# Odd input tiles loaded from GpSimd's queue, a fourth load buffer, and all output stores on SyncE's queue

## The chip, the cores and the metric

The kernel runs on the eight NeuronCores of one Trainium2 chip. Each core computes 2048 of the 16384 tokens; the cores do not exchange data. The metric is the device time of the slowest core in microseconds. The profile is that of one execution on its slowest core, core 3.

## The reference

One layer on x of shape (2, 8192, 1024): a layer norm, a recurrent branch and a mixture of eight experts (two per token), both added to x.

```python
xn = _layernorm(x)
# recurrent branch: u = xn Wi', sp = xn Ws'
state = tanh(state @ A.T + u_t @ B.T) + sp_t ; y_t = state @ C.T ; out = ys @ Wo.T
# experts
logits = xn @ router_weight; top_vals, top_idx = top_k(logits, 2); w = softmax(top_vals)
gate = minimum(gate, 7); up = clip(up, -7, 7)
act = (up + 1) * gate * sigmoid(1.702 * gate)
out = sum_e w[e] * (act @ down_proj[e])
x = x + branch + experts
```

## The kernel before

A core takes its 2048 tokens and the 128 tokens ahead of them (a warm-up for the recurrence), as 17 tiles of 128 tokens by 1024 features in FP32, 512 KB each. The program is one list of instructions for each engine (`te`, `ve`, `sc`, `gp`, `sy`), filled in the order in which the Python code calls `ve(...)`, `sc(...)`, `dma(...)`. Each engine runs its list in order. Semaphores are the only ties between lists; `dma` (issued at L204 in every case) also waits until the last transfer on its own semaphore has landed.

The stages are:
1. Constants: 18 loads on GpSimd's queue (`gp`), the semaphores of the last 16 alternating between `s_lc` and `s_lc3`, so each waits for the one before the last. Then the first weight blocks of expert 0, also on `gp`: Wg, Wu, Wg, Wu, Wd, Wd.
2. Layer norm, in a loop over rounds `col`. Round `col` emits `emitLoad(col)` and `emitA(col)` (VectorE row sum L397 and its small follow-ups to L406, ScalarE sum of squares L408), `emitB(col-1)` (ScalarE square root L424, VectorE reciprocal L431 and normalization L437 into `xnb`), `emitC(col-3)` (eight TensorE transposes L456, ScalarE copy L462 into `xn_fm`), and from rounds 5 and 6 a router product (`emitR1`, L547 and L555) and a top-2 step (`emitR2`, L567 to L577). In rounds 7, 11, 15, 19 and 20 `emit_usp` makes the projections for the recurrence (L482 to L521).
3. The recurrence (128 steps) with the first expert's gate and up products between its steps; then the other experts. These matmuls (L277, L287, L870) fill most of the time. Weights come by `gp` as TensorE frees their buffers.
4. The end, inside the last block of the last expert: for each of four groups of four tiles the sums are transposed (L795), the residual `xres` (loaded on `gp`) is added (L803), and the tile is stored to `y`. An addition waits until the store of the tile two before has landed.

In the kernel before, the load of an even tile of x is issued by SyncE (`sy`), which does nothing else in that stage, and that of an odd tile by ScalarE (`sc`), in its list between its compute instructions. There are three buffers in `xln`; the load of tile k waits until VectorE and ScalarE are done with tile k-3. The stores of `y` go by SyncE and ScalarE in turn.

Of the kernel before, what the change touches and what calls it, by code (L numbers as in the profile page):

```python
# [5 lines left out]
F32 = mybir.dt.float32  # L6
# [5 lines left out]
DM = 1024  # L12
# [23 lines left out]
def build_nc(debug=False, upto="full", ntc_run=None, skip_big=False):  # L36
# [3 lines left out]
    nc = bass.Bass("TRN2", target_bir_lowering=False)  # L40
# [24 lines left out]
    d_y = nc.dram_tensor("y", [NTOK, DM], F32, kind="ExternalOutput").ap()  # L65
# [19 lines left out]
    with ExitStack() as _es:  # L85
# [27 lines left out]
        son1 = _es.enter_context(nc.sbuf_tensor("son1", [1, 128], BF16))  # L113
        ssel = _es.enter_context(nc.sbuf_tensor("ssel", [NEXP, NEXP * 128], BF16))
        sdm = _es.enter_context(nc.sbuf_tensor("sdm", [128, W], F32))
        xln = _es.enter_context(nc.sbuf_tensor("xln", [128, 3, DM], F32))
        xnb = _es.enter_context(nc.sbuf_tensor("xnb", [128, 3, DM], BF16))
        stat = _es.enter_context(nc.sbuf_tensor("stat", [128, 16], F32))
        lgb = _es.enter_context(nc.sbuf_tensor("lgb", [128, 2, 8], F32))
# [32 lines left out]
        s_te = _es.enter_context(nc.semaphore("s_te"))  # L152
# [6 lines left out]
        if True:  # L159
# [28 lines left out]
            sc = mk("sc", "s_sc", self_wait=True)  # L188
# [5 lines left out]
            def dma(eng_key, sem_name, dst, src, wait=()):  # L194
                for sn, val in wait:
                    assert val <= cnt.get(sn, 0), (sn, val, cnt.get(sn, 0), "dma")
                w = tuple(wait)
                if cnt.get(sem_name, 0) > 0:
                    w = ((sem_name, cnt[sem_name]),) + w
                _inc(sem_name, 16)  # L200
                def op(e, dst=dst, src=src, w=w, sem_name=sem_name):
                    for sn, val in w:
                        e.wait_ge(sems[sn], val)
                    e.dma_start(dst, src).then_inc(sems[sem_name], 16)  # L204
                ops[eng_key].append(op)
                return cnt[sem_name]

            try:
# [16 lines left out]
                x_srcs = [d_xw[t * 128:(t + 1) * 128, :] for t in range(WC)] + \  # L225
                         [d_xm[t * 128:(t + 1) * 128, :] for t in range(NMC)]
                ln_free = {}
                xnb_free = {}
# [146 lines left out]
                lnB = {}  # L375

                def emitLoad(tc):
                    par3 = tc % 3
                    wl = []
                    if tc >= 3:  # L380
                        pv, ps = ln_free[par3]
                        wl = [("s_ve", pv), ("s_sc", ps)]
                    lxsem = "s_lx%d" % (tc % 2)
                    lxv = dma("sy" if tc % 2 == 0 else "sc", lxsem,
                              xln[:, par3], x_srcs[tc], wait=wl)
                    lnA[tc] = (lxsem, lxv)

                def emitA(tc):
                    par = tc % 2
                    par3 = tc % 3  # L390
                    lxsem, lxv = lnA[tc]
                    xl = xln[:, par3]
                    ssum = stat[:, par * 8 + 0: par * 8 + 1]
                    negm = stat[:, par * 8 + 1: par * 8 + 2]
                    bb = stat[:, par * 8 + 5: par * 8 + 6]
                    var = stat[:, par * 8 + 2: par * 8 + 3]
                    ve(lambda e, xl=xl, ssum=ssum: e.reduce_sum(ssum, xl, AX),  # L397
                       wait=[(lxsem, lxv)])
                    ve(lambda e, ssum=ssum, negm=negm:
                       e.tensor_scalar_mul(negm, ssum, -1.0 / DM))  # L400
                    bwl2 = [("s_sc", bb_free[par])] if tc >= 2 else []
                    vb = ve(lambda e, negm=negm, bb=bb:
                            e.scalar_tensor_tensor(bb, negm, -1.0, negm,
                                                   ALU.mult, ALU.mult),
                            wait=bwl2)
                    vb = ve(lambda e, bb=bb: e.tensor_scalar_add(bb, bb, EPS))  # L406
                    s2 = sc(lambda e, xl=xl, var=var:
                            e.activation(otm[:, 0], xl, ACT.Square, accum_out=var),  # L408
                            wait=[(lxsem, lxv)])
                    lnB[tc] = (vb, s2)  # L410

                def emitB(tc):
                    par = tc % 2
                    par3 = tc % 3
                    xl = xln[:, par3]
                    xn = xnb[:, par3]
                    negm = stat[:, par * 8 + 1: par * 8 + 2]
                    var = stat[:, par * 8 + 2: par * 8 + 3]
                    sq_ = stat[:, par * 8 + 3: par * 8 + 4]
                    inv = stat[:, par * 8 + 4: par * 8 + 5]  # L420
                    bb = stat[:, par * 8 + 5: par * 8 + 6]
                    vb, s2 = lnB[tc]
                    s3 = sc(lambda e, var=var, sq_=sq_, bb=bb:
                            e.activation(sq_, var, ACT.Sqrt, bias=bb,  # L424
                                         scale=1.0 / DM),
                            wait=[("s_ve", vb)])
                    bb_free[par] = s3
                    vwl = [("s_sc", s3)]
                    if tc >= 2:
                        vwl.append(("s_sc", inv_free[par]))  # L430
                    v3 = ve(lambda e, inv=inv, sq_=sq_: e.reciprocal(inv, sq_),  # L431
                            wait=vwl)
                    xwl = [("s_ve", v3)]
                    if tc >= 3:
                        xwl.append(("s_te", xnb_free[par3]))
                    v4 = ve(lambda e, xn=xn, xl=xl, negm=negm, inv=inv:
                            e.tensor_scalar(xn, xl, negm, inv, ALU.add, ALU.mult),  # L437
                            wait=xwl)
                    inv_free[par] = cnt["s_sc"]
                    ln_free[par3] = (v4, s2)  # L440
                    lnB[tc] = v4

                def emitC(tc):
# [158 lines left out]
                if PH < 0: raise _Done()  # L602
# [5 lines left out]
                           wait=[("s_ve", cnt["s_ve"])])  # L608
                ve(lambda e, nwb=nwb, wmaxb=wmaxb:
                   e.tensor_scalar(nwb, wmaxb, -1.0, 1.0, ALU.mult, ALU.add),  # L610
                   wait=[("s_sc", s_sig)])
# [5 lines left out]
                for mc in range(NMC):  # L617
# [16 lines left out]
                    else:  # L634
# [5 lines left out]
                        lambda e, mc=mc, tbank=tbank:  # L640
                        e.copy(w_fmb[0:8, mc * 128:(mc + 1) * 128],
                               tbank[0:8, 0:128]),
                        wait=[("s_te", t6)])
                    if mc % 4 == 3:
# [5 lines left out]
                        else:  # L650
# [5 lines left out]
                                wait=bwl)  # L656
# [3 lines left out]
                            wait=[("s_te", m_)])  # L660
# [9 lines left out]
                for s in range(NSTEP):  # L670
                    pump(2)
                    b = s % 2
                    if b == 0:
                        for k in range(2):
# [3 lines left out]
                            wl = []  # L678
                            if k == 0:
                                wl = [("s_ve", ve_d_all),  # L680
                                      ("s_sc", ch_act[s - 1] if s > 0 else cnt["s_sc"])]
# [9 lines left out]
                    else:  # L691
# [6 lines left out]
                            wait=wl)  # L698
# [78 lines left out]
                def emit_final_group(stt):  # L777
                    if stt == 0:
                        for mc_ in range(4):
                            emit_final_load(mc_)  # L780
                    for mc in range(stt * 4, stt * 4 + 4):
                        par = mc % 2
                        par4 = mc % 4
                        fosem = "s_ou%d" % par
                        fxsem, lxv = fxload[mc]
                        bank = pbt[par]
                        tvals = []
                        for hc in range(NDC):
                            wl2 = []
                            if hc == 0:  # L790
                                wl2 = [("s_ve", acc_add[(NDC - 1, stt)])]
                                wl2.append(("s_ve", fin_add.get(par, cnt["s_ve"])
                                            if mc >= 2 else cnt["s_ve"]))
                            t_ = te(lambda e, bank=bank, hc=hc, mc=mc:
                                    e.transpose(bank[:, hc * 128:(hc + 1) * 128],  # L795
                                                acc[:, hc, mc * 128:(mc + 1) * 128], sI16[:]),
                                    wait=wl2, inc=(hc in (3, 7)))
                            tvals.append(t_)
                        vwl = [("s_te", tvals[7]), (fxsem, lxv)]
                        if mc >= 2:  # L800
                            vwl.append((fosem, out_done[par]))
                        ve(lambda e, bank=bank, par=par, par4=par4:
                           e.tensor_add(otm[:, par, :], bank[:], xres[:, par4, :]),  # L803
                           wait=vwl)
                        fin_add[par] = cnt["s_ve"]
                        fin_add[par4] = cnt["s_ve"]
                        if mc + 4 < NMC:
                            emit_final_load(mc + 4)
                        out_done[par] = dma("sy" if par == 0 else "sc", fosem,
                                            d_y[mc * 128:(mc + 1) * 128, :],  # L810
                                            otm[:, par], wait=[("s_ve", fin_add[par])])


# [204 lines left out]
```

## Time and profile before

| | us |
|---|---|
| median of 3 runs | 1677.02 (1676.88 to 1678.34) |
| the profiled execution | 1676.9 |
| its span on core 3 | 1675.3 |
| TensorE busy with matmuls | 1488.2 (89% of the span) |
| VectorE busy | 902.5 (54%) |
| ScalarE busy | 560.2 (33%) |
| GpSimd busy | 121.0 (7%) |

The span runs from the first to the last instruction of the core; the execution's own time is 1.6 us longer. The cores' spans lie between 1667.0 and 1675.3 us. TensorE is busy to 80% or more from about 290 us on until near the end; in the first 125 us it is busy to 40% at most in any fortieth of the span.

### The profile page before, as it was taken

Reading aid. Unit: us, or ns where it says so; the run is one execution under the profiler, and the core shown is the slowest. Engines: PE = TensorE matmul, PEld = TensorE weight load, DVE = VectorE, ACT = ScalarE, POOL = GpSimd, SP = SyncE. Lnnn points to the kernel's source line nnn. Section 1 sums busy time; section 2 is a strip of 40 time slices with the busy share of each in tenths; the row PEclk is TensorE's granted clock in tenths of the full one; section 3 lists DMA queues with packets and bytes.
Section 4 is the critical chain, followed back from the end, with each engine's and each line's share of the span. In section 5 each row is a group of like instructions: output and inputs, shape, how many; then the busy total and the mean of one; then the engine's idle time right before and its main releaser. Section 6 shows DMA issues by size and latency. Waiting matters only on the chain.

```text
span 1675.3 us, 25901 instructions; the slowest of 8 cores (1667.0 to 1675.3 us)
## 1 busy us (share of the span) xinstructions
PE 1488.2 (89%) x6998; PEld 670.4 (40%) x6998; DVE 902.5 (54%) x2133; ACT 560.2 (33%) x1013; POOL 121.0 (7%) x230
## 2 busy tenths in 40 slices
PE   0344898899999999999999999999999999999984
PEld 0121444314444444444444444444444444444432
DVE  4454566634566446644664466446653665366543
ACT  3343233450355035503550255125511552155200
POOL 2000000000000000000000000000000000000011
PEclk9865999959999999999999999999999999999985
DMA  5320012102222222232222222212221223222058
GB/s 121 96 63 1 14 26 33 26 6 33 31 39 39 44 32 39 39 45 32 38 39 39 32 39 39 45 26 40 41 42 30 39 39 45 32 39 38 14 109 217
DMA packets 36313, 74.65 MB, mean 45 GB/s; under 512 B 4864, under 2 KB 4864, under 8 KB 36176
## 3 DMA queue, kind: packets, MB, share of 16 engines
q0 software_dynamic: 31424, 55.71, 22.4%
q1 hardware_dynamic: 2448, 8.91, 1.5%
q10 hardware_dynamic: 2304, 8.39, 1.4%
q8 instruction: 63, 1.03, 0.3%
q14 instruction: 74, 0.61, 0.1%
HBM read 120.10 MB, written 8.39 MB: 77 GB/s over the span
## 4 chain that ended last, share of the span: by engine, by line
PE 82%; DMA 6%; DVE 5%; issue 3%; ACT 3%; DVEq 0%; POOL 0%; ACTq 0%; POOLq 0%; SPq 0%
PE pb L287 27%; PE pb L870 26%; PE pb L277 24%; DMA xres<-xm 2%; DMA y<-otm 1%; DVE etu L313 1%; PE pb L739 1%; PE pb L744 1%; ACT et L326 1%; PE pb L482 1%; DMA xln<-xm 1%; PE pb L696 1%; DVE acc L886 1%; DVE etg L318 1%; DVE otm L803 1%
## 5 line engine op out<-in xcount | busy, mean ns | idle before, releaser
L277 PE MATMUL pb<-xn_fm,wgu 128*128 128x512 bf16 x2048 | 496.4, 383 | 1.8 <-ACT wbc L659 1.0
L287 PE MATMUL pb<-xn_fm,wgu 128*128 128x512 bf16 x2048 | 490.7, 380 | 0.0
L870 PE MATMUL pb<-act_w,wdb_ 128*128 128x512 bf16 x2048 | 451.9, 383 | 6.8 <-DVE acc L886 5.9
L886 DVE TENSOR_TENSOR acc<-acc,pb 128x512 bf16<-128x512 bf16 x256 | 176.0, 687 | 276.4 <-PE pb L870 273.8
L870 PEld LDWEIGHTS pb<-act_w,wdb_ 128*128 128x128 bf16 x2048 | 201.3, 99 | 253.8 <-issue 18.0
L277 PEld LDWEIGHTS pb<-xn_fm,wgu 128*128 128x128 bf16 x2048 | 197.7, 99 | 238.9 <-issue 16.6
L287 PEld LDWEIGHTS pb<-xn_fm,wgu 128*128 128x128 bf16 x2048 | 197.8, 98 | 230.3 <-issue 4.3
L307 ACT CAST etu<-pb 128x512 bf16<-128x512 f32 x224 | 131.3, 586 | 256.1 <-PE pb L287 256.1
L326 ACT ACTIVATE et<-etg 128x512 bf16<-128x512 bf16 x256 | 161.2, 630 | 66.4 <-DVE etg L318 32.7
L305 ACT CAST etg<-pb 128x512 bf16<-128x512 f32 x224 | 131.3, 586 | 91.5 <-PE pb L277 90.8
L321 DVE TENSOR_SCALAR etu<-etu,sbu 128x512 bf16<-128x512 bf16 x256 | 91.8, 359 | 111.2 <-ACT etu L307 105.4
L843 ACT CAST wbc<-pb 128x512 bf16<-128x512 f32 x28 | 16.4, 586 | 395.0 <-PE pb L837 393.0
L318 DVE TENSOR_SCALAR etg<-etg,sbg 128x512 bf16<-128x512 bf16 x256 | 90.4, 353 | 81.9 <-DVE act_w L338 38.2
L331 DVE TENSOR_TENSOR et2w<-et,wbc 128x512 bf16<-128x512 bf16 x224 | 95.2, 425 | 54.5 <-DVE etu L324 53.4
L338 DVE TENSOR_TENSOR act_w<-etu,et2w 128x512 bf16<-128x512 bf16 x256 | 108.8, 425 | 26.7
L333 DVE TENSOR_TENSOR et2w<-etg,et2w 128x512 bf16<-128x512 bf16 x224 | 95.3, 425 | 23.3
L204 POOL DMA_DIRECT2D wgu<-Wg x64 | 33.9, 529 | 788.9 <-PE pb L287 544.9
L324 DVE TENSOR_SCALAR etu<-etu 128x512 bf16<-128x512 bf16 x256 | 75.3, 294 | 27.2
L204 POOL DMA_DIRECT2D wdb_<-Wd x64 | 33.8, 528 | 441.6 <-PE pb L870 397.4
L204 POOL DMA_DIRECT2D wgu<-Wu x64 | 34.1, 532 | 240.6 <-DMA wgu<-Wg 219.3
L482 PE MATMUL pb<-xn_fm,sWiT 128*128 128x512 bf16 (+1 forms) x40 | 14.8, 542 | 29.5 <-ACT xn_fm L462 26.5
L705 ACT ACTIVATE gw<-pb 128x64 bf16<-128x64 f32 x96 | 21.4, 223 | 57.8 <-PE pb L696 54.4
(105 smaller groups left out, 524.7 us busy)
## 6 DMA issues: line engine op xcount, KB each, us to landing
wgu<-Wg POOLq DMA_DIRECT2D x64, 256.0 KB, 3.6
wgu<-Wu POOLq DMA_DIRECT2D x64, 256.0 KB, 3.5
wdb_<-Wd POOLq DMA_DIRECT2D x64, 256.0 KB, 3.5
xln<-xm SPq DMA_DIRECT2D x8, 512.0 KB, 3.4
xln<-xm ACTq DMA_DIRECT2D x8, 512.0 KB, 3.4
xres<-xm POOLq DMA_DIRECT2D x16, 256.0 KB, 5.9
y<-otm SPq DMA_DIRECT2D x8, 512.0 KB, 4.7
y<-otm ACTq DMA_DIRECT2D x8, 512.0 KB, 5.4
```

The source lines that it names most:

```text
L204: e.dma_start(dst, src).then_inc(sems[sem_name], 16)
L277: e.matmul(bg_[:, 0:STW], wgu[:, 2 * par, dc, :], rhs, start=(dc == 0), stop=(dc == NDC - 1)),
L287: e.matmul(bu2[:, 0:STW], wgu[:, 2 * par + 1, dc, :], rhs, start=(dc == 0), stop=(dc == NDC - 1)),
L305: cg = sc(lambda e, tg=tg, bg_=bg_: e.copy(tg, bg_[:, 0:STW]), wait=[("s_te", mg)])
L307: cu = sc(lambda e, tu=tu, bu2=bu2: e.copy(tu, bu2[:, 0:STW]), wait=[("s_te", mu2)])
L318: e.tensor_scalar(t1, tg, gbias, LIMIT, ALU.add, ALU.min),
L326: e.activation(t2, t1, ACT.Sigmoid, scale=ALPHA),
L331: e.tensor_mul(t2w, t2, wbs),
L333: ve(lambda e, t3=t3, t1=t1, t2w=t2w: e.tensor_mul(t3, t1, t2w))
L338: e.tensor_mul(act_w[:, fc, stt * STW:(stt + 1) * STW], t5_, t3))
L870: e.matmul(bk[:, 0:STW], wdb_[:, par, ic, :], act_w[:, ic, stt * STW:(stt + 1) * STW], start=(ic == 0), stop=(ic == NDC - 1), skip_group_c ...
L886: e.tensor_add(acc[:, fc, stt * STW:(stt + 1) * STW], acc[:, fc, stt * STW:(stt + 1) * STW], bk[:, 0:STW]),
```

## The change

The loads of odd tiles move from ScalarE's queue to GpSimd's; there are four load buffers, so the load of tile k waits for tile k-4; and all stores of `y` are issued by SyncE. The semaphores, the amount of data and all compute instructions stay.

```diff
-        xln = _es.enter_context(nc.sbuf_tensor("xln", [128, 3, DM], F32))
+        xln = _es.enter_context(nc.sbuf_tensor("xln", [128, 4, DM], F32))
...
                 def emitLoad(tc):
-                    par3 = tc % 3
+                    par4 = tc % 4
                     wl = []
-                    if tc >= 3:
-                        pv, ps = ln_free[par3]
+                    if tc >= 4:
+                        pv, ps = ln_free[par4]
                         wl = [("s_ve", pv), ("s_sc", ps)]
                     lxsem = "s_lx%d" % (tc % 2)
-                    lxv = dma("sy" if tc % 2 == 0 else "sc", lxsem,
-                              xln[:, par3], x_srcs[tc], wait=wl)
+                    lxv = dma("sy" if tc % 2 == 0 else "gp", lxsem,
+                              xln[:, par4], x_srcs[tc], wait=wl)
...
-                        out_done[par] = dma("sy" if par == 0 else "sc", fosem,
-                                            d_y[mc * 128:(mc + 1) * 128, :],
+                        out_done[par] = dma("sy", fosem, d_y[mc * 128:(mc + 1) * 128, :],
                                             otm[:, par], wait=[("s_ve", fin_add[par])])
```

The other edits of the diff only rename the buffer index (`tc % 4` for `xln`, `tc % 3` for `xnb`).

On GpSimd's queue, before, from the last constants into the weights (s_lc3 and s_lw0, s_lw1 count landed loads, s_te TensorE's instructions):

```order
L204 DMA sdm<-dmask 128x128 [waits s_lc3]
L204 DMA wgu<-Wg 128x1024
L204 DMA wgu<-Wu 128x1024 [waits s_lw0]
L204 DMA wgu<-Wg 128x1024
L204 DMA wgu<-Wu 128x1024 [waits s_lw1]
L204 DMA wdb_<-Wd 128x1024 x2
L204 DMA wgu<-Wg 128x1024 [waits s_lw0,s_te]
```

The same place of GpSimd's queue after the change:

```order
L204 DMA sdm<-dmask 128x128 [waits s_lc3]
L204 DMA wgu<-Wg 128x1024
L204 DMA wgu<-Wu 128x1024 [waits s_lw0]
L204 DMA wgu<-Wg 128x1024
L204 DMA wgu<-Wu 128x1024 [waits s_lw1]
L204 DMA wdb_<-Wd 128x1024 x2
L204 DMA xln<-xm 128x1024
L204 DMA xln<-xm 128x1024 [waits s_lx1]
L204 DMA xln<-xm 128x1024 [waits s_lx1,s_ve,s_sc] x6
L204 DMA wgu<-Wg 128x1024 [waits s_lw0,s_te]
```

The eight odd loads stand behind all constants and behind the first six weight blocks. The first of them waits for nothing but its place, the second for the first to land.

On ScalarE, before, the start of the layer norm (its first odd load, then the work on tiles 1 and 2 and the load of tile 3):

```order
L204 DMA xln<-xm 128x1024
L408 ACTIVATE otm,stat<-xln 128x1024 [waits s_sc,s_lx1]
L424 ACTIVATE stat<-stat 128x1 [waits s_sc,s_ve]
L408 ACTIVATE otm,stat<-xln 128x1024 [waits s_sc,s_lx0]
L424 ACTIVATE stat<-stat 128x1 [waits s_sc,s_ve]
L204 DMA xln<-xm 128x1024 [waits s_lx1,s_ve,s_sc]
L408 ACTIVATE otm,stat<-xln 128x1024 [waits s_sc,s_lx1]
```

The same place of ScalarE after the change (line numbers are lower by one or two):

```order
L407 ACTIVATE otm,stat<-xln 128x1024 [waits s_sc,s_lx1]
L422 ACTIVATE stat<-stat 128x1 [waits s_sc,s_ve]
L407 ACTIVATE otm,stat<-xln 128x1024 [waits s_sc,s_lx0]
L422 ACTIVATE stat<-stat 128x1 [waits s_sc,s_ve]
L407 ACTIVATE otm,stat<-xln 128x1024 [waits s_sc,s_lx1]
```

The loads are gone from between the compute instructions; the compute instructions keep their order and their waits, so the sum of squares of tile 1 (the first row) still stands ahead of the square root of tile 0 (the second row).

## Rows read from the trace of the kernel before

**Rows 1.** The page: the chain that ended last, by engine and line; DMA issues.
```profile
PE pb L287 27%; PE pb L870 26%; PE pb L277 24%; DMA xres<-xm 2%; DMA y<-otm 1%; DVE etu L313 1%; PE pb L739 1%; PE pb L744 1%; ACT et L326 1%; PE pb L482 1%; DMA xln<-xm 1%; PE pb L696 1%; DVE acc L886 1%; DVE etg L318 1%; DVE otm L803 1%
...
wdb_<-Wd POOLq DMA_DIRECT2D x64, 256.0 KB, 3.5
```

**Rows 2.** Chain of waits (start, us, what), then GpSimd's timeline (start, us, engine, instruction).
```profile
6.49 5.58 DMA sAT<-AT
...
37.85 4.55 DMA sdm<-dmask
...
44.16 0.53 POOL L204 DMA_DIRECT2D wgu<-Wu  x1 [5.19 <-DMA wgu<-Wg]
...
51.85 0.53 POOL L204 DMA_DIRECT2D wgu<-Wu  x1 [6.63 <-DMA wgu<-Wg]
52.37 1.06 POOL L204 DMA_DIRECT2D wdb_<-Wd  x2
```

**Rows 3.** Timeline of VectorE: row sums of tiles 1, 2, 5, 6, 8, 11, 12, 15, 16.
```profile
11.80 1.22 DVE L397 TENSOR_REDUCE stat<-xln 128x1 f32<-128x1024 f32 x1 [4.50 <-DMA xln<-xm]
15.30 1.22 DVE L397 TENSOR_REDUCE stat<-xln 128x1 f32<-128x1024 f32 x1 [0.17 <-DVE xnb L437]
...
30.78 1.22 DVE L397 TENSOR_REDUCE stat<-xln 128x1 f32<-128x1024 f32 x1 [0.59 <-DMA xln<-xm]
34.48 1.22 DVE L397 TENSOR_REDUCE stat<-xln 128x1 f32<-128x1024 f32 x1 [0.17 <-DVE xnb L437]
...
68.00 1.22 DVE L397 TENSOR_REDUCE stat<-xln 128x1 f32<-128x1024 f32 x1 [0.17 <-DVE rsg L577]
...
84.92 1.22 DVE L397 TENSOR_REDUCE stat<-xln 128x1 f32<-128x1024 f32 x1 [0.17 <-DVE rsg L577]
...
96.05 1.22 DVE L397 TENSOR_REDUCE stat<-xln 128x1 f32<-128x1024 f32 x1 [0.17 <-DVE rsg L577]
...
112.96 1.22 DVE L397 TENSOR_REDUCE stat<-xln 128x1 f32<-128x1024 f32 x1 [0.17 <-DVE rsg L577]
...
123.78 1.22 DVE L397 TENSOR_REDUCE stat<-xln 128x1 f32<-128x1024 f32 x1 [0.17 <-DVE rsg L577]
```

**Rows 4.** GpSimd's DMAs before 60 us: to landing; the landing line is `wdb_`'s.
```profile
sWiT<-WiT POOLq DMA_DIRECT2D x1, 256.0 KB, 4.5
...
sWoT<-WoT POOLq DMA_DIRECT2D x1, 256.0 KB, 6.9
...
sI<-eye POOLq DMA_DIRECT2D x1, 32.0 KB, 3.8
...
sbg<-bg POOLq DMA_DIRECT2D x1, 32.0 KB, 3.8
sbu<-bu POOLq DMA_DIRECT2D x1, 32.0 KB, 2.1
...
DMA to landing us min/median/max: 5.3/5.7/6.1
```

**Rows 5.** Timeline of GpSimd and VectorE around 26 us.
```profile
25.64 0.95 POOL L204 DMA_DIRECT2D sbi<-bi  x1 [1.89 <-DMA sWr<-Wr]
25.67 0.81 DVE L437 TENSOR_SCALAR xnb<-xln,stat 128x1024 bf16<-128x1024 f32 x1 [0.18 <-DVE stat L431]
```

**Rows 6.** Timeline of TensorE, ScalarE and VectorE in rounds 7 and 11.
```profile
56.80 3.57 PE L482 MATMUL pb<-xn_fm,sWiT 128*128 128x512 bf16 x8 [11.95 <-ACT xn_fm L462]
...
81.31 0.15 DVE L406 TENSOR_SCALAR stat<-stat 128x1 f32<-128x1 f32 x1
...
82.90 1.06 ACT L408 ACTIVATE otm<-xln 128x1024 f32<-128x1024 f32 x1 [3.42 <-DMA xln<-xm]
...
85.90 3.57 PE L482 MATMUL pb<-xn_fm,sWiT 128*128 128x512 bf16 x8 [7.22 <-ACT xn_fm L462]
```

**Rows 7.** Waits from 1619 us on: who for whom, us in all, times, longest.
```profile
DVE otm L803 <- DMA y<-otm: 23.8, 10, 6.6
```

**Rows 8.** The end by windows: length, busy us of each engine, PEclk, DMA share, GB/s.
```profile
1640.00:1676.00 36.00, 13.26 (x77) 7.93 (x75) 13.62 (x12) 0.00 (x0) 3.17 (x6) 0.50 0.79 219
```

More of the change, by code:

```diff
@@ L389, in emitA @@
                     par = tc % 2
-                    par3 = tc % 3
                     lxsem, lxv = lnA[tc]
-                    xl = xln[:, par3]
+                    xl = xln[:, tc % 4]
                     ssum = stat[:, par * 8 + 0: par * 8 + 1]
@@ L413, in emitB @@
                     par = tc % 2
-                    par3 = tc % 3
-                    xl = xln[:, par3]
-                    xn = xnb[:, par3]
+                    xl = xln[:, tc % 4]
+                    xn = xnb[:, tc % 3]
                     negm = stat[:, par * 8 + 1: par * 8 + 2]
@@ L434, in emitB @@
                     if tc >= 3:
-                        xwl.append(("s_te", xnb_free[par3]))
+                        xwl.append(("s_te", xnb_free[tc % 3]))
                     v4 = ve(lambda e, xn=xn, xl=xl, negm=negm, inv=inv:
@@ L439, in emitB @@
                     inv_free[par] = cnt["s_sc"]
-                    ln_free[par3] = (v4, s2)
+                    ln_free[tc % 4] = (v4, s2)
                     lnB[tc] = v4
```

## The prediction

> **What bounds the kernel now.** The page first. Of the chain that ended last 77% are the three groups of expert matmuls (27 + 26 + 24), and the loads of x have 1% [rows 1]. The change touches none of those matmuls. It touches two ends of the program, so the next views are the chain of waits and the timelines of the first 160 us and of the last 55 us.
>
> At the start, what comes first is not the arithmetic. GpSimd's queue issues the constants one after another, each waiting for an earlier one to land, and then six weight blocks [rows 2]. The chain ran through that queue until the last constant was issued at 37.85 us [rows 2], since TensorE's first router product (L547) waits for all constants. By then tiles 0 to 6 of x had been through their row sums: those of tiles 1 and 2 began at 11.80 and 15.30 us, those of tiles 5 and 6 at 30.78 and 34.48 us [rows 3]. So in the kernel before, work on x and loading of constants ran side by side. From about 54 us on (tile 7) VectorE and the odd loads on ScalarE's queue set the pace: tile 8 began at 68.00, and the row sum of tile 16 began at 123.78 us [rows 3]. I measure the stage by that last time. What follows it has no load of x in it and should only be shifted, and so should the experts, which take their pace from TensorE.
>
> **The odd tiles behind the constants.** The change puts the load of tile 1 on GpSimd's queue behind everything in rows 2. In the old run the last of that, two `wdb_` loads of 0.53 us each, was issued from 52.37 to 53.43 us [rows 2]. Tile 0 needs nothing of it, but ScalarE and VectorE work in order: A(1) stands ahead of B(0) on both, so after A(0) both stop until tile 1 is there. Before, that was 11.80 us.
>
> When does tile 1 land? First without any speed-up: issued at 53.4. The two landed 5.3 and 6.1 us after their issues [rows 4], so the second at 52.91 + 6.1 = 59.0. Tile 1 is next in the same queue. Loads of 256 KB that were issued 0.53 us apart landed 0.53 + 6.1 - 5.3 = 1.3 us apart, and 512 KB of FP32 should take 1.5 to 2: about 60.8 us.
>
> But the queue's chain will be faster, because only tiles 0 and 2 are then being loaded beside it (the load of tile 4 waits for B(0), which stands behind A(1)). Term by term along the chain:
> - sAT took 5.58 us [rows 2] beside the loads of tiles 1 and 2. The sI load beside tile 0 alone took 3.8 [rows 4]: saves 1.8.
> - sWiT took 4.5 [rows 4]; the same kind of load takes 3.5 in the steady stage [rows 1]: saves 1.0.
> - sWoT took 6.9 [rows 4], with sWsT just ahead and tiles 3 and 4 beside it; 3.5 plus most of one spacing of 1.3 is 4.6: saves 2.3.
> - sbi took 0.95 us to issue where others take 0.53, beside an `xnb` of VectorE [rows 2, 5], and sbo on the same chain likewise; without such a neighbour: saves 0.8.
> - sbg took 3.8, its like sbu 2.1 [rows 4]; I take 2.6: saves 1.2.
> - GpSimd waited 5.19 us for the first Wg with no load of x in flight: nothing saved. It waited 6.63 for the second, with tiles 7 and 8 in flight [rows 2]; 3.5 plus one spacing and a little is 4.9: saves 1.7.
>
> Together 8.8, so tile 1 is issued at 44.6 and, 7.2 later (6.1 - 0.5 + 1.6), lands at about 51.8 us. The ends: no saving, 60.8; every load at its fastest of rows 1 and 4 (3.5 for 256 KB, 2.1 for small ones), about 47. I take 51.8 because each term rests on a row of its own.
>
> **The tiles after tile 1.** Here the change does help. A round of the loop is A of tile k, B of k-1, transposes of k-3, and from round 6 on a router step. The rounds that I add:
> - 1 to 2: 3.5 (11.80 to 15.30). 2 to 6: four of 3.7 (30.78 to 34.48) [rows 3]. Sum 18.3. The load of tile 5 is issued when B(1) is done, about 7 us after tile 1, lands by 11.5, and is needed at 14.6: hidden. Tile 3 lands by 5 and is needed at 7.2.
> - 6 to 7: 5.6, a third of 68.00 to 84.92 [rows 3], a full round that VectorE fills.
> - Rounds 7, 11 and 15 carry a projection (L482 to L521), and there the old odd load cost time: in round 11 ScalarE stood 3.42 us until it had landed at 82.90, and so made the copy for the projection late [rows 6]. Without it the wait that ends last is the square root of tile 10, whose bias VectorE finished at about 81.46 (L406, 81.31 + 0.15): square root at 81.5, copy from 81.9 to 82.9, projection at 83.2, 2.7 earlier than 85.90 [rows 6]. So 11 to 12 is 96.05 - 84.92 - 2.7 = 8.4, and 15 to 16 is 123.78 - 112.96 - 2.6 = 8.2. In round 7 the old projection began at 56.80 [rows 6], 11.2 before round 8 at 68.00; it can now begin 1.7 before the row sum of round 7, as in round 11: 7 to 8 is 9.6.
> - 8 to 11 and 12 to 15 are three rounds each that VectorE fills: 16.9 (68.00 to 84.92) and 16.9 (96.05 to 112.96) [rows 3], unchanged.
> Sum from tile 1 to tile 16: 18.3 + 5.6 + 9.6 + 16.9 + 8.4 + 16.9 + 8.2 = 83.9.
>
> So tile 16 comes at 51.8 + 83.9 = 135.7 us instead of 123.78: later by 11.9. TensorE has all its expert work ahead and the first weights are loaded by then, so nothing gives the time back. The fourth buffer by itself is in these numbers: it lets an even load start one round earlier, but even tiles were hardly waited for.
>
> The Trainium skill (SBUF — State Buffer, the box on the "DVE blocks DMA" trap) says that a DMA issued by GpSimd has its descriptors written by GpSimd's cores, which cannot write them while VectorE runs certain wide FP32 operations. This speaks against moving the odd loads there. The trace agrees in kind, with a small price: 0.95 instead of 0.53 us [rows 5]. By that row each odd load costs 0.4 more, which the slack of 2 us or more hides; my sum is the same with the rule and without it.
>
> **The stores.** All 16 stores of y now go through SP's queue in order. No compute stands in that queue, and each store waits for the same addition as before, so issue costs nothing. Whether one queue lands them sooner or later the old trace does not show. VectorE waited 23.8 us in all for them [rows 7], with the DMA engines 79% busy after 1640 us [rows 8]. In one queue a store no longer shares the engines with the next one (sooner for it, later for the next); the bytes are the same. I take 0. Of the 23.8 us an eighth either way, 3 us, is my bound; all but the whole of it is a rival below.
>
> The Trainium skill (DMA: Bandwidth & Descriptors, Issuing engines are not separate DMA queues) says that DMAs from all issuing engines run on the same 16 engines. By it the store edit is worth about nothing too; no row of one kernel can show it.
>
> **Sum.** The profiled execution took 1676.9 us (span 1675.3), 0.1 under the median of the runs, 1677.02. 1676.9 + 11.9 = 1688.8 us.
>
> **The rivals.**
> - *The constants' chain does not get faster* (its loads are slow by their own latency, or because eight cores read at once): tile 1 at 60.8, tile 16 at 144.7, +20.9: about 1697.8. For it: the first Wg was slow with no x in flight, 5.19 us of waiting [rows 2] against 3.5 to landing in the steady stage. Against it: the slow rows stand exactly beside loads of x. Chance 0.2.
> - *Each small load much faster*: tile 1 at 47, tile 16 at 130.9, +7: 1684. Chance 0.12, at the side of my forecast.
> - *The tail gains more than the head loses.* Place: L803's wait for the stores. If two thirds of the 23.8 us went, 16, the time would be 1676.9 + 11.9 - 16 = 1672.8; the mechanism decides from 12 us upward. For it: the waits end on stores [rows 7]. Against it: the engines are 79% busy there [rows 8], and the order of two transfers does not change their sum. Chance 0.05.
> - *The head does not lose*, because the wait of tile 1 is absorbed: it would need a later stage that waited for something else than the head. The only such thing in the first 160 us was the constants, and these come first in the same queue. Then 1677, chance 0.03.
> My forecast, with its own range 1685 to 1693, has 0.6.
>
> **The numbers.** A change within 0.2% (3.4 us) is about what a measurement of this kernel cannot tell from none. Faster by more 0.04, the same 0.05, slower 0.91. The range goes from the low end of the head with a gaining tail (1676.9 + 7 - 3 = 1681) to no speed-up of the chain (1698).
>
> **What the profile after would show.** The first xln load of GpSimd between 42 and 54 us; the row sum of tile 1 at about 52, with a DMA of xln as its releaser; between it and the one of tile 16 about 84 us; no DMA rows on ScalarE's queue; projections starting before VectorE's row sum of the same round; everything after it shifted by the same amount; VectorE's wait for the stores within 3 us of the old 23.8. A row sum of tile 1 before 40 us, or 12 us less of that wait, would prove me wrong.

## The result: 0.9 to 1.0% slower

The changed kernel took 1692.09 us (median of 10 runs) against 1676.53 for the kernel before on the same chip (10 runs). The ratio is 1.0104, 95% interval 1.0076 to 1.0133. It was timed a second time beside the experiments below: 1690.46 against 1675.37, ratio 1.0086, interval 1.0072 to 1.0100, which is 12 to 17 us. The forecast was 1688.8, range 1681 to 1698. (Some executions of most versions run several per cent longer, with a lower clock on one die or both; they are in the medians given here but not in the ratios, though the first ratio still holds one of 1708.5 us, without which it would be 1.009.)

The profiled execution of the changed kernel took 1690.7 us, with a span of 1689.2 on its slowest core, core 6. First its chain of waits over the first 60 us (start, us, what):

```profile
6.85 3.99 DMA sBT<-BT
...
11.37 4.79 DMA sWiT<-WiT
...
16.69 4.47 DMA sWoT<-WoT
...
21.71 2.41 DMA sbi<-bi
...
31.97 0.59 POOL sdm L204
32.56 4.19 DMA wgu<-Wg
...
37.80 5.28 DMA wgu<-Wg
...
45.17 8.41 DMA xln<-xm
53.67 1.23 DVE stat L396
```

In the kernel before the same chain left GpSimd's queue at the last constant, `sdm` [rows 2]. Now it goes on through both Wg blocks and into the load of tile 1. The timelines of VectorE and ScalarE show what stood still for it:

```profile
53.66 1.06 ACT L407 ACTIVATE otm<-xln 128x1024 f32<-128x1024 f32 x1 [46.11 <-DMA xln<-xm]
53.67 1.22 DVE L396 TENSOR_REDUCE stat<-xln 128x1 f32<-128x1024 f32 x1 [46.53 <-DMA xln<-xm]
...
57.17 1.22 DVE L396 TENSOR_REDUCE stat<-xln 128x1 f32<-128x1024 f32 x1 [0.17 <-DVE xnb L435]
...
68.50 1.22 DVE L396 TENSOR_REDUCE stat<-xln 128x1 f32<-128x1024 f32 x1 [0.17 <-DVE xnb L435]
72.21 1.22 DVE L396 TENSOR_REDUCE stat<-xln 128x1 f32<-128x1024 f32 x1 [0.17 <-DVE xnb L435]
77.73 1.22 DVE L396 TENSOR_REDUCE stat<-xln 128x1 f32<-128x1024 f32 x1 [0.17 <-DVE rsg L575]
87.50 1.22 DVE L396 TENSOR_REDUCE stat<-xln 128x1 f32<-128x1024 f32 x1 [0.17 <-DVE rsg L575]
...
104.41 1.22 DVE L396 TENSOR_REDUCE stat<-xln 128x1 f32<-128x1024 f32 x1 [0.17 <-DVE rsg L575]
112.50 1.22 DVE L396 TENSOR_REDUCE stat<-xln 128x1 f32<-128x1024 f32 x1 [0.17 <-DVE rsg L575]
...
129.40 1.22 DVE L396 TENSOR_REDUCE stat<-xln 128x1 f32<-128x1024 f32 x1 [0.17 <-DVE rsg L575]
138.63 1.22 DVE L396 TENSOR_REDUCE stat<-xln 128x1 f32<-128x1024 f32 x1 [0.17 <-DVE rsg L575]
```

These are the row sums of tiles 1, 2, 5, 6, 7, 8, 11, 12, 15 and 16. VectorE and ScalarE each stood still for 46 us, until tile 1 had landed; from then on no row sum among these waits for a load. Tile 16 comes at 138.63 instead of 123.78 [rows 3], 14.9 us later, and the span is 13.9 us longer.

Both profiled kernels are shown on their own slowest core, so a difference of single cores mixes the change with the spread among cores. The table therefore takes all eight. It is the mean over the cores, for this pair and for all experiments, of the start of the row sums (L392 to L398, by version) of tiles 1, 8 and 16, the time from there to the first addition of the end (L803 or L801), from that to the core's last instruction, and the span:

| mean over 8 cores, us | tile 1 | tile 8 | tile 16 | to first addition | to the end | span |
|---|---|---|---|---|---|---|
| before | 11.0 | 66.0 | 121.3 | 1496.7 | 53.2 | 1671.3 |
| changed | 51.2 | 84.0 | 135.2 | 1496.8 | 53.6 | 1685.6 |
| changed, second profile | 49.8 | 82.9 | 134.0 | 1496.8 | 53.3 | 1684.1 |
| stores alone | 10.7 | 63.9 | 119.1 | 1496.8 | 54.3 | 1670.1 |
| loads and buffer alone | 50.2 | 83.1 | 134.1 | 1496.9 | 53.3 | 1684.3 |
| fourth buffer alone | 11.0 | 65.6 | 123.7 | 1496.7 | 53.8 | 1674.1 |
| changed, weights behind x | 35.1 | 68.0 | 119.0 | 1496.9 | 54.1 | 1670.1 |
| all loads on SyncE | 7.6 | 58.0 | 109.1 | 1496.6 | 53.5 | 1659.2 |
| the same, three buffers | 8.0 | 57.3 | 109.6 | 1496.5 | 52.4 | 1658.5 |
| all on SyncE, constants freed | 7.9 | 47.3 | 98.4 | 1496.9 | 54.3 | 1649.6 |

Of the 14.3 us by which the mean span grew, 13.9 are there when tile 16 begins. The 1497 us behind it are the same within 0.5 us in every version: nothing gives the head's loss back, and nothing adds to it. (TensorE sets the pace for most of that stretch: it is busy to 80% or more from 168 us on, earlier than the 290 given above; between 84 and 125 us it is busy to 44%.) The tail moves by about 1 us either way. Such means also differ between executions: the version with the stores alone has the head of the kernel before, and its tile 16 comes at 119.1 instead of 121.3; the two profiles of the changed kernel differ by 1.2.

### The profile page after: what moved, and what is told of

It reads as the page before. It is cut to its first block, busy times and chain, and to the rows that moved or that the text cites. A ratio compares the mean times of both kernels' runs of the same rounds, so it can differ in the third digit from the quotient of the medians.

```text
span 1689.2 us, 25845 instructions; the slowest of 8 cores (1682.2 to 1689.2 us)
## 1 busy us (share of the span) xinstructions
PE 1482.5 (88%) x6944; PEld 669.8 (40%) x6998; DVE 902.5 (53%) x2133; ACT 560.3 (33%) x1013; POOL 124.9 (7%) x238
## 4 chain that ended last, share of the span: by engine, by line
PE 81%; DVE 6%; DMA 5%; issue 3%; ACT 3%; DVEq 0%; POOL 0%; another core or an unknown queue 0%; ACTq 0%; POOLq 0%; SPq 0%
PE pb L287 26%; PE pb L867 25%; PE pb L277 24%; DMA y<-otm 2%; DVE etu L313 1%; PE pb L742 1%; ACT et L326 1%; PE pb L737 1%; PE pb L480 1%; DMA xln<-xm 1%; DVE otm L801 1%; DVE stat L396 1%; DVE acc L883 1%; PE pb L694 1%; PE pb L492 1%
## 5 line engine op out<-in xcount | busy, mean ns | idle before, releaser
L867 PE MATMUL pb<-act_w,wdb_ 128*128 128x512 bf16 x2000 | 445.7, 382 | 9.6 <-DVE acc L883 5.9
L307 ACT CAST etu<-pb 128x512 bf16<-128x512 f32 x224 | 131.3, 586 | 256.1 <-PE pb L287 256.1
L305 ACT CAST etg<-pb 128x512 bf16<-128x512 f32 x224 | 131.3, 586 | 91.0 <-PE pb L277 90.2
L454 PE MATMUL pbtA<-sI,xnb 128*128 128x128 bf16 x72 | 7.9, 278 | 70.2 <-DVE xnb L435 61.4
L396 DVE TENSOR_REDUCE stat<-xln 128x1 f32<-128x1024 f32 x17 | 20.7, 1220 | 52.6 <-DMA xln<-xm 46.5
```

What stands on the lines that cost most here:

```text
L305: cg = sc(lambda e, tg=tg, bg_=bg_: e.copy(tg, bg_[:, 0:STW]), wait=[("s_te", mg)])
L307: cu = sc(lambda e, tu=tu, bu2=bu2: e.copy(tu, bu2[:, 0:STW]), wait=[("s_te", mu2)])
L867: e.matmul(bk[:, 0:STW], wdb_[:, par, ic, :], act_w[:, ic, stt * STW:(stt + 1) * STW], start=(ic == 0), stop=(ic == NDC - 1), skip_group_c ...
```

## The experiments

**The stores alone.** The kernel before with one edit:

```diff
-                        out_done[par] = dma("sy" if par == 0 else "sc", fosem,
+                        out_done[par] = dma("sy", fosem,
```

> The kernel before with only the store edit: all 16 stores of y on SyncE's queue, loads and buffers as before. My theory (the bytes and the engines are the same): within 3 us of the kernel before, with the last 55 us of the span between 52 and 58. Rival 1, one queue costs something and is part of the 15.6 us that the whole change lost: slower by 3 us or more. Rival 2, the tail gains: faster by 2 to 3 us, as the profiled tail of the changed kernel is 1.7 us shorter (53.0 against 54.7 from the first addition L803/L801 to the end).

Measured: 1676.58 us, ratio 1.0006 (0.9996 to 1.0015). The tail is 54.3 us in the mean over the cores against 53.2. My theory stands, and both rivals fall: one queue instead of two for the stores is worth less than can be told here.

**The loads and the buffer alone.** The changed kernel with that line put back:

> The changed kernel with the stores in turn on two queues as before; so loads and fourth buffer alone. If the head carries the whole loss: slower than before by 14 to 17 us, row sum of tile 1 at 49 to 54 us, tile 16 at 132 to 139. If the stores carry part, less than 12.

Measured: 1690.13 us, ratio 1.0087 (1.0072 to 1.0102), with tile 1 at 47.7 to 52.5 and tile 16 at 131.3 to 137.0 over the cores. This is the ratio of the whole change when timed again (1.0086). The head carries the loss.

**Place in the queue, or GpSimd's way of loading?** The changed kernel with the six weight blocks put behind the odd loads:

```diff
-                for fc in range(2):
-                    sched_wdma("g", 0, fc); sched_wdma("u", 0, fc)
-                sched_wdma("d", 0, 0); sched_wdma("d", 0, 1)
...
+                for fc in range(2):
+                    sched_wdma("g", 0, fc); sched_wdma("u", 0, fc)
+                sched_wdma("d", 0, 0); sched_wdma("d", 0, 1)
                 ve_xn_all = cnt["s_ve"]
```

> The changed kernel with the six first weight blocks moved behind the odd loads in GpSimd's queue. If the place in the queue is what costs: tile 1 is issued when the last constant is (about 32.5) and lands at 36 to 37, 14.6 earlier than in the changed kernel; rounds as before, 83.5 to tile 16, so tile 16 at about 120; time about 15 under the changed kernel, 1675 to 1678, no slower than the kernel before. If instead GpSimd's way of loading is what costs (each odd load slow or blocked), the rounds from tile 1 to 16 keep it and the time stays above 1685.

Measured: 1674.33 us, ratio to the kernel before 0.9981 (0.9958 to 1.0003). Tile 1 came at 35.1, 16.1 earlier than in the changed kernel, and tile 16 at 119.0, 16.2 earlier. The loads are still GpSimd's, and the rounds from tile 1 to 16 take 83.9 us against 84.0. Its chain of waits around tile 1 (start, us, what):

```profile
27.05 2.00 DMA sbu<-bu
29.59 1.71 DMA son<-on
32.46 3.37 DMA xln<-xm
```

The load lands 3.4 us after its issue instead of 8.4: it no longer stands behind three weight blocks. So the place in the queue is the whole loss: with the six weight blocks out of the way, tile 16 comes 15 to 16 us earlier than in the two profiles of the changed kernel, at least as much as the change had lost. The kernel is then level with the kernel before, though tile 1 still comes 24 us later (35.1 against 11.0): the kernel before took 110.3 us from tile 1 to tile 16, 26 us more than these 84, so it waited too.

**All loads on SyncE.** The changed kernel with one word changed:

```diff
-                    lxv = dma("sy" if tc % 2 == 0 else "gp", lxsem,
+                    lxv = dma("sy", lxsem,
```

> The changed kernel with all loads of x on SyncE's queue (fourth buffer and stores as in the change). Theory: both costs of the odd loads go, the wait behind the constants and the wait on ScalarE. Tile 7 no longer waits for a load after the constants (row sum at about 48 instead of 53.7), projections in rounds 7, 11, 15 start about 2 to 2.7 earlier each: tile 16 at about 111 instead of 121 to 124, time about 1664, 13 under the kernel before. Rival: VectorE and the constants set the pace anyway, and it is within 3 us of the kernel before.

Measured: 1665.46 us, ratio 0.9936 (0.9923 to 0.9949), 10.7 us faster than the kernel before. Tile 7 began at 46.4 in the mean (52.3 before), tile 8 at 58.0 (66.0), tile 16 at 109.1 (121.3). The rival falls. Tile 16 came about 2 us earlier than expected, and the gain of 10.7 us was 2 us smaller than the 13 expected. In the chain of waits of this version only constants are left ahead of the first router product (start, us, what):

```profile
13.24 4.78 DMA sCT<-CT
18.54 5.31 DMA sWsT<-WsT
24.38 3.53 DMA sWr<-Wr
...
34.08 1.91 DMA sdb<-dbr
...
38.34 3.66 DMA sdm<-dmask
42.13 0.37 PE pb L545 x8
```

**The constants' chain.** The last version, and eight semaphores for the 16 constants (the lines that declare the eight are left out):

```diff
-                    dma("gp", "s_lc" if j % 2 == 0 else "s_lc3", dst, csrc)
-                lc_wait = [("s_lc", cnt["s_lc"]), ("s_lc3", cnt["s_lc3"])]
+                    dma("gp", "s_lcx%d" % (j % 8), dst, csrc)
+                lc_wait = [("s_lcx%d" % i, cnt["s_lcx%d" % i]) for i in range(8)]
```

> All loads of x on SyncE's queue as in the previous experiment, and the 16 constants counted by eight semaphores instead of two, so each waits for the eighth before it and not for the second. Theory: with the odd loads out of the way, the chain of constants (last issued at 32 to 38 us) is what holds the first router product, and with it the rounds; it now ends at 20 to 26 us. Then tile 1 at 8 to 10 plus the 84 that the rounds take without waits gives tile 16 at 92 to 97 instead of 109, and a time of 1648 to 1655. Rival: the constants then collide with the first loads of x, tile 1 comes late, and less than 5 us are won.

Measured: 1654.03 us, ratio 0.9873 (0.9860 to 0.9887), 21 us under the kernel before and the fastest version here. Its chain of waits:

```profile
9.41 0.53 POOL sWiT L206
9.94 0.79 POOL sWsT L206
10.73 0.50 POOL sWoT L206
11.24 12.50 DMA sWr<-Wr
...
24.80 5.25 DMA sdm<-dmask
30.18 0.37 PE pb L547 x8
```

The first router product starts at 30.2 instead of 42.1 on the slowest cores, and at 29.1 instead of 40.4 in the mean. The last constant was issued at 24.8, inside the expected 20 to 26, but it took 5.25 us and tile 16 came at 98.4, 1.4 past the upper end. The rival falls: tile 1 came at 7.9 against 7.6, and about 11 us are won over the version before. The constants do land later than there: `sWr`, a load of 16 KB, took 12.50 us instead of 3.53. It now lies behind three 256 KB constants issued just ahead of it, and loads of x run beside it in both versions. How much of the gain this cost, and which of the two neighbours costs it, was not tested.

**Is it the fourth buffer?** All loads on SyncE, with three buffers (`[128, 3, DM]`, `tc % 3`):

> All loads of x on SyncE's queue, but three load buffers as in the kernel before (stores all on SyncE). If the fourth buffer matters: a load can only start two rounds ahead, about 4 us before it is needed in the early rounds, and loads took 3.4 to 7 us, so tile 16 comes 2 us or more later than with four (111 or more). If it does not: tile 16 at 109, time within 2 us of the four-buffer version, 1665. I expect 0 to 2 us slower.

Measured: 1665.29 us, ratio 0.9937 (0.9923 to 0.9951). The same as with four.

**The fourth buffer alone.** The kernel before with `[128, 4, DM]` and `tc % 4`:

> The kernel before with the fourth load buffer alone (odd loads on ScalarE's queue, stores in turn). ScalarE issues an odd load in its place in order, after the buffer is free anyway; even loads may start one round earlier. I expect 0 to 3 us faster than the kernel before, tile 16 at 118 to 122. If the buffer by itself were the gain of the all-SyncE version, it would be 8 us or more faster.

Measured: 1678.90 us, ratio 1.0026 (1.0017 to 1.0035): 4 us slower, where I had expected 0 to 3 faster. This is a miss. Tile 8 comes as early as before (65.6), but tile 16 is 2.4 us later in the mean, 4.6 later than with the stores alone. The timeline of ScalarE and of its and SyncE's DMA issues in rounds 9 to 11, on core 5 of this version:

```profile
67.54 0.33 ACTq L204 DMA_DIRECT2D xln<-xm  x1
71.60 1.06 ACT L407 ACTIVATE otm<-xln 128x1024 f32<-128x1024 f32 x1 [4.07 <-DMA xln<-xm]
...
76.36 30.46 SPq L204 DMA_DIRECT2D xln<-xm  x3
78.32 0.34 ACTq L204 DMA_DIRECT2D xln<-xm  x1
83.14 1.06 ACT L407 ACTIVATE otm<-xln 128x1024 f32<-128x1024 f32 x1 [4.84 <-DMA xln<-xm]
```

The same two loads in the kernel before, also on core 5:

```profile
78.88 0.34 ACTq L204 DMA_DIRECT2D xln<-xm  x1
...
82.44 0.33 SPq L204 DMA_DIRECT2D xln<-xm  x1
```

With three buffers ScalarE waited 3.41 us in round 11 on this core, and SyncE's even load started only when the odd one had landed. Now SyncE starts it at 76.36, 2 us ahead of ScalarE's odd load at 78.32, both are in flight while ScalarE stands and waits for the odd one, and the wait is 4.84. In the mean over the cores the wait in round 11 rose from 3.33 to 4.35 us. The median to landing of the odd loads between 60 and 125 us rose from 3.3 (core 5 of the kernel before) to 4.2. That the collision is what costs is read from these rows and was not tested by itself.

**The change again.** No edit:

> The changed kernel once more, timed on the same chip as the other three, for the size of the loss: the interval of the first timing ran from 0.8 to 1.3%. Averaged over the cores, tile 16 should come 13 to 15 us later than in the kernel before, the rest within 1 us, and the time 14 to 17 us above it (0.8 to 1.0%).

Measured: 1690.46 us, ratio 1.0086 (1.0072 to 1.0100), tile 16 at 134.0 in the mean, 12.7 after the kernel before and so just short of the expected 13 to 15. The size is thus 12 to 17 us, with 14.4 in the middle.

## Why the prediction was right, and where its sizes were off

**The step that carries it was right.** Tile 1 waits for its place behind the constants and six weight blocks, both compute engines wait for tile 1, and nothing later gives it back. The loads alone give the whole loss, and moving the weights away gives it back.

**When tile 1 lands.** Forecast 51.8; measured 53.7 on the slowest core, 51.2 in the mean (48.5 to 53.7). It was issued at 45.17 where I had 44.6. Of the 8.8 us that the queue should gain, 8.3 came (53.43 to 45.17), though not term by term: the last constant was issued 5.9 earlier (37.85 to 31.97) where I had 7.1; GpSimd's wait for the first Wg fell from 5.19 [rows 2] to 4.18, where I had kept it; that for the second from 6.63 to 5.27, where I had 4.9. Part of the agreement is luck, since these misses go both ways. The landing took 8.4 instead of 7.2. The rival that the chain gets no faster (tile 1 at 60.8) is refuted on every core.

**The rounds behind it.** Forecast 83.9 from tile 1 to tile 16; measured 84.0 in the mean, 85.0 on the slowest core. On that core: tiles 7 to 8, 9.8 (forecast 9.6); 11 to 12, 8.1 (8.4); 15 to 16, 9.2 (8.2). ScalarE's copies and the projections (L480, was L482) show the step that should win time, with the square root's bias L405 as the wait that ends last:

```profile
100.81 0.15 DVE L405 TENSOR_SCALAR stat<-stat 128x1 f32<-128x1 f32 x1
101.06 0.29 ACT L422 ACTIVATE stat<-stat 128x1 f32<-128x1 f32 x1 [0.79 <-DVE stat L405]
...
101.50 1.01 ACT L460 COPY xn_fm<-pbtA 128x1024 bf16<-128x1024 bf16 x1
...
102.76 3.49 PE L480 MATMUL pb<-xn_fm,sWiT 128*128 128x512 bf16 x8 [4.58 <-DVE rt L565]
...
106.09 1.89 PE L492 MATMUL pb<-xn_fm,sWsT 128*128 128x512 bf16 x8
...
127.75 3.57 PE L480 MATMUL pb<-xn_fm,sWiT 128*128 128x512 bf16 x8 [4.59 <-DVE rt L565]
...
131.11 3.00 PE L492 MATMUL pb<-xn_fm,sWsT 128*128 128x512 bf16 x8
```

The projection of round 11 starts at 102.76, 1.65 before the row sum of tile 11 at 104.41, as forecast (before it was 0.98 behind: 85.90 and 84.92 [rows 3, 6]). The extra microsecond of round 15 is TensorE's: L492 took 3.00 us there against 1.89 in round 11.

**The term that was mis-sized: the base of the subtraction.** I forecast tile 16 at 135.7, and the mean over the cores is 135.2. But I subtracted 123.78, core 3 of the kernel before, the slowest by its whole span; the mean over the cores was 121.3. A sum of typical durations was set against one late core. From mean to mean the loss is 13.9 us, not 11.9. From slowest core to slowest core it is 14.9 (123.78 to 138.63), and there the same 3 us show as a landing 1.9 later and rounds 1.1 longer than forecast, mostly in round 15. The single executions do not allow a finer account: with 119.1 (stores alone, the same head) for the kernel before and 134.0 (second profile) for the changed one, the loss from mean to mean could be anything from 12.7 to 16.1 us. The times themselves lie about 15 us apart.

**The stores.** Forecast 0, and that held. The sign that I named for it has the same fault as the base above: VectorE's wait for the stores should have stayed within 3 us of 23.8 [rows 7]. First the kernel before from 1619 us on, on core 3, then the changed kernel from 1630 us on, on core 6 (who for whom, us, times, longest):

```profile
DVE otm L803 <- DMA xres<-xm: 3.9, 3, 1.5
...
POOL xres L204 <- DMA xres<-xm: 32.8, 10, 5.0
...
DVE otm L801 <- DMA y<-otm: 15.0, 8, 3.4
DVE otm L801 <- DMA xres<-xm: 9.3, 4, 3.5
```

From the one core to the other the wait for the stores is 8.8 us shorter, and that for `xres`, the residual tiles, 5.4 longer. But 23.8 was the longest of the eight cores of the kernel before, where this wait runs from 12.4 to 23.8. In the mean over the cores it is 17.7 before and 14.7 in the changed kernel (from 1633 us on), and the wait for `xres` 7.9 and 10.9: what one wait loses the other gains. The first addition to the end took 54.7 us on the slowest core before and 53.0 here, 53.2 and 53.6 in the mean: the stage did not get shorter. The tail as a rival winner needed 12 us or more less of waiting and a shorter stage, and neither came.

**The rule against GpSimd's loads.** The Trainium skill (SBUF — State Buffer, the box on the "DVE blocks DMA" trap) warns that VectorE can keep GpSimd from writing descriptors. Here the eight `xln` issues of GpSimd took 0.53 us, one of them 0.56:

```profile
L204 POOL DMA_DIRECT2D xln<-xm x8: 530/530/560, 45.2 to 117.0; - x8
```

So the 0.4 us of [rows 5] was not paid. But this is no test of the rule: the 0.95 us there stood beside a normalization of VectorE (`xnb`, L437), and in the changed kernel none of the eight was issued beside one. The first two were issued when no normalization ran, and each of the other six waits for the normalization of an earlier tile and was issued 0.6 us after it had ended, on every core. What the runs show is that in this place the price was nothing: with the weights out of the way the kernel with GpSimd's loads was level with the kernel before.

## What to carry to other kernels

Before a load is moved to another engine's queue, read what stands ahead of it there, waits and all: an idle engine late in a stage can have the longest line at its start. Take the load off a compute engine, but onto a queue that is empty when the first tile is due. And when a forecast is a sum of typical durations, subtract the mean over the cores, not the core that happened to be the slowest; a wait, too, is compared from mean to mean.

## What the runs showed that I had not expected

- A deeper buffer alone can cost: 4 us (ratio 1.0026, 1.0017 to 1.0035), with ScalarE's wait in round 11 at 4.35 instead of 3.33 us in the mean over the cores.
- Two semaphores for 16 constants instead of eight cost about 11 us (1665.46 to 1654.03, ratios 0.9936 and 0.9873, in two versions that differ in nothing else), once the loads of x did not hide it.
- The same eight matmuls (L492, 128x512) took 1.89 us in round 11 and 3.00 in round 15 of one execution. The windows of the two rounds (length, busy us of TensorE, weight loads, VectorE, ScalarE, GpSimd, granted clock, DMA share, GB/s) show the granted clock at 0.90 and 0.79, so more of the second window ran at 1.2 GHz:

```profile
104.40:112.50 8.10, 5.46 (x46) 2.93 (x45) 4.47 (x14) 3.40 (x7) 0.00 (x0) 0.90 0.35 129
...
129.40:138.60 9.20, 6.62 (x46) 3.23 (x45) 4.46 (x13) 3.37 (x7) 0.00 (x0) 0.79 0.00 0
```
